# Attention of a one-core block kernel: the first low part of the next projection moves behind the join of the row maxima, and two row-maximum scores move ahead of a pair's first scores

## Chip, core and metric

One core of one Trainium2 chip. The metric is the device time of one execution in microseconds (us), median of several runs of the whole kernel.

## What is computed

Tokens x (4 x 1024, width 256) are normalised, go through causal differential attention with 8 heads and through a mixture of 16 experts (4 per token) plus a shared expert, and both results are added to x. What matters here is the attention of one pair (batch b, head h): two score matrices of 1024 x 1024, each with its own softmax, subtracted, times the values.

```
q, k = prep(q), prep(k)                       # two halves of 16 columns per head
scores = einsum('bhqd,bhkd->bhqk', q, k) / sqrt(16)
attn = softmax(scores + causal)
attn = attn[:, :8] - attn[:, 8:] * lambda
out = einsum('bhqk,bhkd->bhqd', attn, v)      # then a norm, and the product with wo
x = x + attention(xn) + ffn(xn)
```

## The kernel before, in words

The program has a part that projects and normalises tokens, a routing part, the attention (`attention`, from about 125 to 930 us of the profile) and the experts with the output (`feed_forward`). Each engine's program is written out by hand, in order; engines are coupled by semaphores alone. Nothing reorders the work but the text.

The attention runs over 32 pairs (NPAIR). In step n all engines do pair n's softmax and values and, for later pairs, the preparation:

- **Projection of pair n+3** (`project`, TensorE, L790): queries and keys of a pair, in two halves of 512 tokens, into the lower bank of `ps_s0` and of `ps_s1`. ScalarE rounds each half (`high_part`, `qk_hi`, L912), VectorE forms the rest (`low_part`, `qk_lo`, L958) and counts `lo_out`. SyncE then copies both into the stacked operand `stack` of that pair (`stack_pair`, 12 transfers, only when both halves are there).
- **Row maxima of pair n+1** (`side`, TensorE, L807; `side_maxima`, VectorE, L969 and L972): 24 parts, numbered 0 to 23 (NPART), are the untransposed scores in pieces of up to 512 columns. They go in turn to the two banks of `ps_x`, so part m waits until VectorE has reduced part m-2 (`side_max`). Masked parts are a custom instruction and an accumulator read (L969), the others a plain reduction (L972). Then `join_maxima` (L976) joins them, TensorE transposes the joined maxima (`turn_max`, L814) into `ps_x`'s second bank, `negate_max` (L981) writes them to `max_row`, and SyncE places that row in `stack` (`place_max`, L615).
- **Softmax of pair n** (`score`, L831, TensorE; `exp`, L919, ScalarE; `cut_diagonal`, L719, GpSimd): transposed scores of key block c = 0 to 7 and half h go to `ps_s0` and `ps_s1`; the placed row subtracts the maximum inside the product, so a pair's first `score` waits for `max_placed`. It waits for `lo_out` of pair n+2 too, since it overwrites the projection's bank. `score(c, h)` waits for the exponential two places back.
- **Values** (`value`, L847) accumulate in `ps_o` from the cut exponentials. Block 0 waits for `ob_done` of the pair before, since `ps_o` must have been read.
- **The way out of pair n-1 / n**: `copy_out` (VectorE, L987) copies `ps_o` when pair n's values are complete; in the next step `turn_out` (TensorE, L855) transposes the copy back into `ps_o`, and `combine` (VectorE, L993 to L1000; o_a, o_b) scales the two softmaxes.

TensorE's order within a step comes from three tables. SIDE gives for each block c how many parts stand before that block's two scores, behind them, and at the end of the block. PROJECT gives the quarter of the projection that a block carries (c = 4 to 7), VALUES the value products. `turn_out` stands at c = 0 behind the scores and the parts "behind" them; `turn_max` at the end of c = 6. VectorE goes through the parts in their order, with `combine` behind part 1, and then joins, negates, forms the second low half and copies out. Steps 0 to 28 project (29 of them); steps 29 and 30 have parts but no projection, step 31 neither.

```
for c in range(QB):
    before, behind, last = SIDE.get(c, (0, 0, 0))
    some(before)
    score(n, p, c, 0)
    score(n, p, c, 1)
    some(behind)
    if c == 0 and turns:
        turn_out(n - 1)
```

Of the kernel before, what the change touches and what calls it, by code (L numbers as in the profile page):

```python
# [49 lines left out]
NPART = len(PARTS)  # L50


SIDE = {0: (0, 2, 1), 1: (0, 1, 0), 2: (2, 2, 0), 3: (2, 2, 0), 4: (2, 0, 2), 5: (2, 0, 2), 6: (2, 0, 2)}
VALUES = {1: (0,), 2: (1,), 3: (2,), 4: (3,), 6: (4, 5), 7: (6, 7)}
PROJECT = {4: (0, 0), 5: (0, 1), 6: (1, 0), 7: (1, 1)}
LOW_AT = NPART - 4
NB = 3


def wait(eng, sem, count):  # L60

    if not isinstance(count, int) or count > 0:
        eng.wait_ge(sem, count)
# [447 lines left out]
def attention(nc, ctx, wqk, pair_weights, xT, xT_dram, v_all, ident, lam_sum, o_dram,  # L511
# [50 lines left out]
    def projection(n, half):  # L562

        if isinstance(n, int) and n < NB:
            return (ps_x, ps_s[0], ps_s[1])[n][:, half * GRP:(half + 1) * GRP]
        return ps_s[half][:, 0:GRP]
# [5 lines left out]
    def part_bank(n, m):  # L572
        bank = bank_of(n, m)
        if bank >= 2:
            return ps_o[:, (bank - 2) * GRP:(bank - 1) * GRP]
        return ps_x[:, bank * GRP:(bank + 1) * GRP]
# [204 lines left out]
    def _(pe):  # L781
# [76 lines left out]
        def step(n, p, sides=True, projects=True, turns=True):  # L858
            parts = iter(range(NPART) if sides else ())

            def some(count):
                for _, m in zip(range(count), parts):
                    side(n + 1, (p + 1) % NB, m)
# [4 lines that stand above are left out]
# [85 lines left out]
    @block.vector  # L953
    def _(dve):
        def low_part(n, half):
            cols = slice(half * GRP, (half + 1) * GRP)
            dve.wait_ge(hi_out, 2 * n + half + 1)
            nc.vector.tensor_tensor(qk_lo[:, cols], projection(n, half), qk_hi[:, cols].bitcast(F32), ALU.subtract  # L958
                                    ).then_inc(lo_out, 1)

        def side_maxima(n, p, m):
            h, i, k0, k1 = PARTS[m]
            dve.wait_ge(side_scores, NPART * n + m + 1)
            if k1 == (i + 1) * P:
                dve.sem_inc(part_seen, 1)
            width = k1 - k0
            out, part = part_max[:, p, h * QB + i, k0 // GRP:k0 // GRP + 1], part_bank(n, m)[:, 0:width]
            if k1 == (i + 1) * P:
                nc.vector.tensor_tensor_reduce(masked_part[:, m % 4, 0:width], part, mask[:, GRP - width:GRP], 1.0,  # L969
                                               -3e38, ALU.add, ALU.max, out).then_inc(side_max, 1)  # L970
            else:
                nc.vector.tensor_reduce(out, part, AX_X, ALU.max).then_inc(side_max, 1)  # L972

        def join_maxima(n, p):
            dve.wait_ge(side_max, NPART * (n + 1))
            nc.vector.tensor_reduce(row_max[:, p, :], part_max[:, p], AX_X, ALU.max).then_inc(max_joined, 1)  # L976

        def negate_max(n):
            dve.wait_ge(max_in_psum, n + 1)
            wait(dve, max_placed, 16 * n)  # L980
            nc.vector.tensor_scalar(max_row[:], ps_x[0:2 * QB, GRP:GRP + P], -1.0, None, ALU.mult  # L981
                                    ).then_inc(max_turned, 1)

        def copy_out(n):
            dve.wait_ge(pv_done, QB * (n + 1))
            wait(dve, o_turned, n)
            nc.vector.tensor_copy(o_raw[:], ps_o[:]).then_inc(o_copied, 1)  # L987

        def combine(n):

            turned = ps_o[:].rearrange("q (i f) -> q i f", f=P)
            dve.wait_ge(o_turned, n + 1)
            nc.vector.reciprocal(rden[:], turned[:, :, DH::2 * DH]).then_inc(rden_done, 1)  # L993
            dve.wait_ge(rden_done, n + 1)
            wait(dve, o_done, n)
            nc.vector.tensor_scalar(rlam[:], rden[:, :, 1], neg_lam[:, 0:1], None, ALU.mult).then_inc(rlam_done, 1)
            nc.vector.tensor_tensor(o_a[:], turned[:, :, 0:DH], rden[:, :, 0:1].broadcast_to([P, QB, DH]), ALU.mult
                                    ).then_inc(oa_done, 1)
            dve.wait_ge(rlam_done, n + 1)
            nc.vector.tensor_tensor(o_b[:], turned[:, :, 2 * DH:3 * DH],  # L1000
                                    rlam[:].unsqueeze(2).broadcast_to([P, QB, DH]), ALU.mult).then_inc(ob_done, 1)

        def step(n, p, sides=True, projects=True, turns=True):

            for m in range(NPART if sides else 0):
                side_maxima(n + 1, (p + 1) % NB, m)
                if m == 1 and turns:
                    combine(n - 1)
                if m == LOW_AT - 1 and projects:
                    low_part(n + 3, 0)  # L1010
            if sides:
                join_maxima(n + 1, (p + 1) % NB)
                negate_max(n + 1)
            elif turns:
                combine(n - 1)
            if projects:
                low_part(n + 3, 1)
            copy_out(n)

        nc.vector.memset(o_raw[STK:STK + 1, :], 1.0).then_inc(ones_a, 1)  # L1020

        nc.vector.memset(part_max[:], -3e38).then_inc(max_filled, 1)
        dve.wait_ge(max_filled, 1)
        dve.wait_ge(mask_1, 1)
        low_part(0, 0)
        low_part(0, 1)
        low_part(1, 0)
        low_part(1, 1)
        for m in range(NPART):
            side_maxima(0, 0, m)  # L1030
        join_maxima(0, 0)
        negate_max(0)
        low_part(2, 0)
        low_part(2, 1)

        dve.wait_ge(lam_a, 1)
        nc.vector.tensor_tensor(neg_lam[:], lam_exp[:, 1:2], lam_exp[:, 0:1], ALU.subtract).then_inc(lam_b, 1)
        dve.wait_ge(lam_b, 1)
        nc.vector.tensor_scalar(neg_lam[:], neg_lam[:], -L_INIT, None, ALU.add).then_inc(lam_b, 1)
        dve.wait_ge(lam_b, 2)  # L1040
        step(0, 0, turns=False)
        for n in range(1, TRIPS * NB + 1):
            step(n, n % NB)
        n = TRIPS * NB + 1

        step(n, n % NB)
        step(n + 1, (n + 1) % NB, projects=False)
        step(n + 2, (n + 2) % NB, projects=False)
        step(n + 3, (n + 3) % NB, sides=False, projects=False)
        combine(NPAIR - 1)  # L1050
# [555 lines left out]
```

## Time and profile before

| what | value |
|---|---|
| median of 3 runs | 1370.1 us (1369.67 to 1370.65) |
| profiled execution's own time | 1371.85 us |
| its span, first to last instruction | 1370.1 us |
| TensorE busy, share of the span | 1210.9 us, 88% |
| VectorE / ScalarE / GpSimd busy | 866.9 / 608.3 / 488.8 us |
| mean granted TensorE clock | 0.959 of full speed |

A matmul's end is modelled, so busy times of back-to-back matmuls overlap a little; their starts say more than their ends. "PEld" is TensorE's loading of the stationary operand, which can run beside a matmul. A row of a timeline gives the start, the duration from first start to last end of the merged instructions, and in brackets the idle time of that engine before and what ended it.

### The profile page before, as it was taken

Reading aid. Unit: us, or ns where it says so; the run is one execution under the profiler, and the core shown is the slowest. Engines: PE = TensorE matmul, PEld = TensorE weight load, DVE = VectorE, ACT = ScalarE, POOL = GpSimd, SP = SyncE. Lnnn points to the kernel's source line nnn. Section 1 sums busy time; section 2 is a strip of 40 time slices with the busy share of each in tenths; the row PEclk is TensorE's granted clock in tenths of the full one; section 3 lists DMA queues with packets and bytes.
Section 4 is the critical chain, followed back from the end, with each engine's and each line's share of the span. In section 5 each row is a group of like instructions: output and inputs, shape, how many; then the busy total and the mean of one; then the engine's idle time right before and its main releaser. Section 6 shows DMA issues by size and latency. Waiting matters only on the chain. (4 is left out here: it accounts for less than half of the span.)

```text
span 1370.1 us, 22552 instructions
## 1 busy us (share of the span) xinstructions
PE 1210.9 (88%) x6756; PEld 829.6 (61%) x6756; DVE 866.9 (63%) x2312; ACT 608.3 (44%) x1061; POOL 488.8 (36%) x929
## 2 busy tenths in 40 slices
PE   5527999999999999999999999982998999999985
PEld 4514555555555555555555555442898999888874
DVE  7675666666666666666666666635555555488786
ACT  3204444444444444444444444444666666544431
POOL 0011344444344344443443543430000000377775
PEclk9857999999999999999999999995999999999998
DMA  5406335345344354353453443574455555356763
GB/s 171 149 13 168 101 97 148 91 112 138 86 122 125 86 141 107 97 144 92 115 133 86 130 117 82 141 211 163 155 170 169 170 179 177 106 173 219 249 202 104
DMA packets 155780, 186.34 MB, mean 136 GB/s; under 512 B 50192, under 2 KB 115216, under 8 KB 154640
## 3 DMA queue, kind: packets, MB, share of 16 engines
q1 hardware_dynamic: 142608, 149.24, 39.2%
q0 software_dynamic: 13056, 35.67, 8.1%
q8 instruction: 59, 0.97, 0.3%
q14 instruction: 57, 0.47, 0.1%
HBM read 73.43 MB, written 60.82 MB: 98 GB/s over the span
## 5 line engine op out<-in xcount | busy, mean ns | idle before, releaser
L919 ACT ACTIVATE probs<-ps_s 128x512 f32<-128x512 f32 (+7 forms) x512 | 305.4, 648 | 441.0 <-PE ps_s L831 440.9
L847 PE MATMUL ps_o<-probs,v_ones 128*64 128x512 f32 (+3 forms) x1536 | 292.5, 501 | 2.5 <-POOL probs L719 1.3
L719 POOL TENSOR_SCALAR_AFFINE_SELECT probs<-probs 128x128 f32<-128x128 f32 x512 | 146.7, 294 | 393.4 <-ACT probs L919 388.9
L969 DVE CUSTOM_DVE_ANT_0 masked_part<-ps_x,mask 128x128 bf16<-128x128 f32 x504 | 235.9, 484 | 68.1 <-PE ps_x L807 67.9
L807 PE MATMUL ps_x<-stack 96*128 96x128 f32 x756 | 251.8, 396 | 25.7 <-DVE part_max L972 21.9
L972 DVE TENSOR_REDUCE part_max<-ps_x 128x1 f32<-128x512 f32 x252 | 173.9, 690 | 133.2 <-PE ps_x L807 125.8
L807 PEld LDWEIGHTS ps_x<-stack 96*128 96x128 f32 x756 | 133.5, 190 | 195.0 <-DVE part_max L969 101.2
L1190 POOL DMA_INDIRECT picked<-slot_results,rows x128 | 132.4, 1034 | 299.3 <-DMA slot_results<-ys 255.5
L831 PE MATMUL ps_s<-stack 97*128 97x512 f32 (+3 forms) x768 | 195.0, 362 | 18.1 <-DMA stack<-max_row 15.3
L847 PEld LDWEIGHTS ps_o<-probs,v_ones 128*64 128x64 f32 x1536 | 93.7, 136 | 113.9 <-issue 79.2
L831 PEld LDWEIGHTS ps_s<-stack 97*128 97x128 f32 x768 | 125.6, 191 | 45.7 <-DMA stack<-max_row 22.8
L742 POOL DMA_INDIRECT slot_tokens<-token,token_rows x128 | 126.5, 988 | 47.7 <-issue 44.3
L1535 PE MATMUL ps_h<-we_hi,xs_hi 128*128 x288 | 91.1, 316 | 14.7 <-issue 14.7
L790 PE MATMUL ps_s<-xT,wq_hi 128*128 128x512 f32 x248 | 98.7, 402 | 3.2 <-POOL wq_lo L725 3.2
L1466 PE MATMUL ps_h<-xg,we_hi 128*128 128x512 f32 x256 | 87.4, 403 | 0.0
L1535 PE MATMUL ps_h<-w_lo_all,xs_hi 128*128 x288 | 82.5, 287 | 0.0
L1535 PE MATMUL ps_h<-we_hi,xs_lo 128*128 x288 | 81.8, 284 | 0.0
L1391 DVE TENSOR_TENSOR gT_lo<-ps_c,gT_hi 128x256 fp32r<-128x256 f32 x72 | 30.5, 424 | 67.4 <-ACT gT_hi L1257 67.3
L958 DVE TENSOR_TENSOR qk_lo<-ps_s,qk_hi 128x512 fp32r<-128x512 f32 x62 | 42.5, 688 | 47.7 <-ACT qk_hi L912 47.7
L1535 PEld LDWEIGHTS ps_h<-we_hi,xs_hi 128*128 128x128 f32 x288 | 55.4, 192 | 24.9 <-issue 22.8
L1370 DVE SCALAR_TENSOR_TENSOR res<-picked,gate,res 128x256 f32<-128x256 f32 x128 | 52.0, 477 | 11.6 <-DMA picked<-slot_results,rows 11.6
L1263 ACT ACTIVATE ys<-ps_y 128x512 f32<-128x512 f32 x72 | 43.0, 597 | 31.0 <-PE ps_y L1555 31.0
(186 smaller groups left out, 1947.6 us busy)
## 6 DMA issues: line engine op xcount, KB each, us to landing
stack<-qk_hi SPq DMA_DIRECT2D x256, 128.0 KB
xs<-slot_tokens SPq DMA_DIRECT2D x72, 256.0 KB, 2.9
slot_results<-ys SPq DMA_DIRECT2D x72, 256.0 KB, 2.0
stack<-qk_lo SPq DMA_DIRECT2D x128, 128.0 KB
tokens_turned<-xT SPq DMA_DIRECT2D x32, 256.0 KB, 3.5
xg<-tokens_turned SPq DMA_DIRECT2D x8, 1024.0 KB, 8.0
x_in<-in_L_attn_x SPq DMA_DIRECT2D x8, 512.0 KB, 4.2
wq_raw<-in_L_attn_wqk SPq DMA_DIRECT2D x32, 128.0 KB, 3.2
```

The lines of the kernel that those rows point to most:

```text
L719: pool.affine_select(out=probs[:, at, q0:q0 + P], in_=probs[:, at, q0:q0 + P], compare_op=ALU.is_ge, fill=0.0, base=0, pattern=[[1, P]], c ...
L742: pool.indirect_dma_start(out=slots, out_offset=bass.IndirectOffsetOnAxis(ap=token_rows[:, p, k:k + 1].bitcast(U32), axis=0), in_=token[:, ...
L790: last = nc.tensor.matmul(projection(n, half), w[:, c, :], xt[:, c, bass.ds((n // NH) * S + half * GRP, GRP)], start=(c == 0 and i == 0), ...
L807: last = nc.tensor.matmul(part_bank(n, m)[:, 0:k1 - k0], stack[0:STK, p, Q[h], i * P:(i + 1) * P], stack[0:STK, p, K[h], k0:k1], start=Tru ...
L831: last = nc.tensor.matmul(ps[:, q0:q1], stack[0:STK + 1, p, K[h], c * P:(c + 1) * P], stack[0:STK + 1, p, Q[h], q0:q1], start=True, stop=True)
L847: last = nc.tensor.matmul(ps_o[h * 64:(h + 1) * 64, q0:q1], v_ones[:, p, c, :], probs[:, at, first:first + q1 - q0], start=(c == 0), stop= ...
L919: nc.scalar.activation(probs[:, at, q0:q1], ps_s[h][:, c * P:S], ACT.Exp, scale=SCALE).then_inc(exped, 1)
L969: nc.vector.tensor_tensor_reduce(masked_part[:, m % 4, 0:width], part, mask[:, GRP - width:GRP], 1.0, -3e38, ALU.add, ALU.max, out).then_i ...
L972: nc.vector.tensor_reduce(out, part, AX_X, ALU.max).then_inc(side_max, 1)
L1190: pool.indirect_dma_start(out=picked[:, u % 2, j, k], out_offset=None, in_=slot_out, in_offset=bass.IndirectOffsetOnAxis(ap=rows[:, at:at ...
L1466: last = nc.tensor.matmul(ps_h[e % 2][:, i, :], w[:, E + e, at:at + H], xg[:, g % 2, a, c, :], start=(k == 1), stop=(k == 3 * DC))
L1535: last = nc.tensor.matmul(ps_hs(i)[:, j], a[:, i % 2, j, c], w[:, mine, span].rearrange("p e n -> p (e n)"), start=(k == 1), stop=(k == 3 ...
```

## The change

Two edits. The table SIDE puts parts 0 and 1 of pair n+1 ahead of the two scores of block 0, where they stood behind them; part 2 stays at the end of the block. And VectorE's first low half of pair n+3 moves from between parts 19 and 20 to between `join_maxima` and `negate_max`. No instruction is added or removed.

```
-SIDE = {0: (0, 2, 1), 1: (0, 1, 0), 2: (2, 2, 0), 3: (2, 2, 0), 4: (2, 0, 2), 5: (2, 0, 2), 6: (2, 0, 2)}
+SIDE = {0: (2, 0, 1), 1: (0, 1, 0), 2: (2, 2, 0), 3: (2, 2, 0), 4: (2, 0, 2), 5: (2, 0, 2), 6: (2, 0, 2)}
...
-LOW_AT = NPART - 4
...
                 side_maxima(n + 1, (p + 1) % NB, m)
                 if m == 1 and turns:
                     combine(n - 1)
-                if m == LOW_AT - 1 and projects:
-                    low_part(n + 3, 0)
             if sides:
                 join_maxima(n + 1, (p + 1) % NB)
+                if projects:
+                    low_part(n + 3, 0)
                 negate_max(n + 1)
```

VectorE at the end of a step, from part 19 on, before. A masked part is two rows of L969; the numbers in `ps_s0` and `ps_s1` tell the halves of the projection apart:

```order
L969 ISA masked_part,part_max<-ps_x,mask 128x256 [waits side_scores]
L969 ISA part_max 128x1
L958 TENSOR_TENSOR qk_lo<-ps_s0,qk_hi 128x512 [waits hi_out]
L972 TENSOR_REDUCE part_max<-ps_x 128x1 [waits side_scores]
L969 ISA masked_part,part_max<-ps_x,mask 128x384 [waits side_scores]
L969 ISA part_max 128x1
L972 TENSOR_REDUCE part_max<-ps_x 128x1 [waits side_scores]
L969 ISA masked_part,part_max<-ps_x,mask 128x512 [waits side_scores]
L969 ISA part_max 128x1
L976 TENSOR_REDUCE row_max<-part_max 128x16 [waits side_max]
L981 TENSOR_SCALAR max_row<-ps_x 16x128 [waits max_placed,max_in_psum]
L958 TENSOR_TENSOR qk_lo<-ps_s1,qk_hi 128x512 [waits hi_out]
```

The same place in the changed kernel, where each line number is one lower:

```order
L968 ISA masked_part,part_max<-ps_x,mask 128x256 [waits side_scores]
L968 ISA part_max 128x1
L971 TENSOR_REDUCE part_max<-ps_x 128x1 [waits side_scores]
L968 ISA masked_part,part_max<-ps_x,mask 128x384 [waits side_scores]
L968 ISA part_max 128x1
L971 TENSOR_REDUCE part_max<-ps_x 128x1 [waits side_scores]
L968 ISA masked_part,part_max<-ps_x,mask 128x512 [waits side_scores]
L968 ISA part_max 128x1
L975 TENSOR_REDUCE row_max<-part_max 128x16 [waits side_max]
L957 TENSOR_TENSOR qk_lo<-ps_s0,qk_hi 128x512 [waits hi_out]
L980 TENSOR_SCALAR max_row<-ps_x 16x128 [waits max_placed,max_in_psum]
L957 TENSOR_TENSOR qk_lo<-ps_s1,qk_hi 128x512 [waits hi_out]
```

The low half from `ps_s0` now stands between the join and the negation; parts 20 to 23 follow part 19 directly.

TensorE where one step ends and the next begins, from the last value products on, before:

```order
L847 MATMUL ps_o<-probs,v_ones 64x128 [waits cut]
L847 MATMUL ps_o<-probs,v_ones 64x128
L831 MATMUL ps_s0<-stack 128x512 [waits exped,lo_out,max_placed]
L831 MATMUL ps_s0<-stack 128x512
L831 MATMUL ps_s1<-stack 128x512 [waits exped,lo_out]
L831 MATMUL ps_s1<-stack 128x512
L807 MATMUL ps_x<-stack 128x128 [waits stacked]
L807 MATMUL ps_x<-stack 128x256 [waits max_turned]
L855 MATMUL ps_o<-ident,o_raw 128x128 [waits o_copied]
L855 MATMUL ps_o<-ident,o_raw 128x128 x7
L807 MATMUL ps_x<-stack 128x384 [waits side_max]
L831 MATMUL ps_s0<-stack 128x384 [waits exped]
```

And in the changed kernel:

```order
L846 MATMUL ps_o<-probs,v_ones 64x128 [waits cut]
L846 MATMUL ps_o<-probs,v_ones 64x128
L806 MATMUL ps_x<-stack 128x128 [waits stacked]
L806 MATMUL ps_x<-stack 128x256 [waits max_turned]
L830 MATMUL ps_s0<-stack 128x512 [waits exped,lo_out,max_placed]
L830 MATMUL ps_s0<-stack 128x512
L830 MATMUL ps_s1<-stack 128x512 [waits exped,lo_out]
L830 MATMUL ps_s1<-stack 128x512
L854 MATMUL ps_o<-ident,o_raw 128x128 [waits o_copied]
L854 MATMUL ps_o<-ident,o_raw 128x128 x7
L806 MATMUL ps_x<-stack 128x384 [waits side_max]
L830 MATMUL ps_s0<-stack 128x384 [waits exped]
```

The two short products into `ps_x` (parts 0 and 1) stand ahead of the four products of block 0, and the transposes of L855 (L854 now) follow those directly.

## Rows read from the trace of the kernel before

**Rows 1.** The page's first section: busy time of each engine.

```profile
PE 1210.9 (88%) x6756; PEld 829.6 (61%) x6756; DVE 866.9 (63%) x2312; ACT 608.3 (44%) x1061; POOL 488.8 (36%) x929
```

**Rows 2.** Busy time and granted clock of one step: span, engines (instructions), PEclk, DMA.

```profile
502.55:527.66 25.11, 23.96 (x119) 13.53 (x118) 16.35 (x49) 11.03 (x19) 11.53 (x25) 1.00 0.45 117
```

**Rows 3.** The same view of a short stretch of step 29.

```profile
877.50:880.50 3.00, 3.00 (x11) 0.82 (x10) 0.92 (x4) 0.00 (x0) 0.00 (x0) 0.56 0.00 0
```

**Rows 4.** Groups by line from 155 to 855 us: TensorE's parts and scores.

```profile
L807 PE MATMUL ps_x<-stack 96*128 96x512 f32 (+3 forms) x670 | 220.6, 392 | 18.7 <-DVE part_max L972 18.7
...
L831 PE MATMUL ps_s<-stack 97*128 97x512 f32 (+3 forms) x668 | 167.1, 358 | 12.5 <-DMA stack<-max_row 12.5
```

**Rows 5.** Timeline of TensorE: parts 20 to 23, values, maxima's transpose.

```profile
498.45 0.78 PE L807 MATMUL ps_x<-stack 96*128 96x512 f32 x2 [0.67 <-DVE part_max L972]
500.01 0.95 PE L807 MATMUL ps_x<-stack 96*128 96x512 f32 x2
...
500.89 1.72 PE L847 MATMUL ps_o<-probs,v_ones 128*64 128x512 f32 x8
502.55 0.28 PE L814 MATMUL ps_x<-ident,row_max 128*16 128x128 f32 x1
```

**Rows 6.** Timeline of the load queue there: part 23's load.

```profile
500.46 0.19 PEld L807 LDWEIGHTS ps_x<-stack 96*128 96x128 f32 x1 [0.29 <-DVE part_max L969]
```

**Rows 7.** Timeline of VectorE there: first low half, parts 21 and 22, join, negation.

```profile
498.65 0.69 DVE L958 TENSOR_TENSOR qk_lo<-ps_s,qk_hi 128x512 fp32r<-128x512 f32 x1
...
500.32 0.08 DVE L969 DVE_READ_ACCUMULATOR2_ANT part_max<- 128x1 f32 x1
500.52 0.69 DVE L972 TENSOR_REDUCE part_max<-ps_x 128x1 f32<-128x512 f32 x1
...
501.88 0.19 DVE L976 TENSOR_REDUCE row_max<-part_max 128x16 f32<-128x32 f32 x1
502.86 0.28 DVE L981 TENSOR_SCALAR max_row<-ps_x 16x128 fp32r<-16x128 f32 x1 [0.79 <-PE ps_x L814]
```

**Rows 8.** Timeline of step 30, without projection: the same place.

```profile
900.94 0.78 PE L807 MATMUL ps_x<-stack 96*128 96x512 f32 x2 [0.66 <-DVE part_max L972]
...
902.56 0.08 DVE L969 DVE_READ_ACCUMULATOR2_ANT part_max<- 128x1 f32 x1
902.70 0.19 PEld L807 LDWEIGHTS ps_x<-stack 96*128 96x128 f32 x1 [0.29 <-DVE part_max L969]
...
903.12 0.20 PEld L847 LDWEIGHTS ps_o<-probs,v_ones 128*64 128x64 f32 x4 [0.24 <-POOL probs L719]
```

**Rows 9.** Timeline behind it, all engines: placed row, second low half, copy, scores.

```profile
503.17 0.53 SPq L615 DMA_DIRECT2D stack<-max_row  x1
...
503.68 0.87 PE L847 MATMUL ps_o<-probs,v_ones 128*64 128x256 f32 x8
...
504.42 0.69 DVE L958 TENSOR_TENSOR qk_lo<-ps_s,qk_hi 128x512 fp32r<-128x512 f32 x1 [1.28 <-ACT qk_hi L912]
504.99 1.20 PE L831 MATMUL ps_s<-stack 97*128 97x512 f32 x4 [0.44 <-DMA stack<-max_row]
505.03 1.21 DVE L987 COPY o_raw<-ps_o 128x1024 f32<-128x1024 f32 x1
...
506.03 0.39 PE L807 MATMUL ps_x<-stack 96*128 96x128 f32 x2
506.29 1.09 PE L855 MATMUL ps_o<-ident,o_raw 128*128 128x128 f32 x8
```

**Rows 10.** Timeline further on: second scores of block 1, part 3, value block 0.

```profile
507.75 0.30 PEld L831 LDWEIGHTS ps_s<-stack 97*128 97x128 f32 x2 [0.16 <-ACT probs L919]
...
508.19 0.41 DVE L1000 TENSOR_TENSOR o_b<-ps_o,rlam 128x256 f32<-128x256 f32 x1
508.27 0.39 PE L807 MATMUL ps_x<-stack 96*128 96x512 f32 x1
...
508.67 0.23 PEld L847 LDWEIGHTS ps_o<-probs,v_ones 128*64 128x64 f32 x4 [0.45 <-issue]
```

More of the change, by code:

```diff
@@ L50 @@
 NPART = len(PARTS)
-SIDE = {0: (0, 2, 1), 1: (0, 1, 0), 2: (2, 2, 0), 3: (2, 2, 0), 4: (2, 0, 2), 5: (2, 0, 2), 6: (2, 0, 2)}
+SIDE = {0: (2, 0, 1), 1: (0, 1, 0), 2: (2, 2, 0), 3: (2, 2, 0), 4: (2, 0, 2), 5: (2, 0, 2), 6: (2, 0, 2)}
 VALUES = {1: (0,), 2: (1,), 3: (2,), 4: (3,), 6: (4, 5), 7: (6, 7)}
 PROJECT = {4: (0, 0), 5: (0, 1), 6: (1, 0), 7: (1, 1)}
-LOW_AT = NPART - 4
 NB = 3
@@ L1008, in step @@
                     combine(n - 1)
-                if m == LOW_AT - 1 and projects:
-                    low_part(n + 3, 0)
             if sides:
                 join_maxima(n + 1, (p + 1) % NB)
+                if projects:
+                    low_part(n + 3, 0)
                 negate_max(n + 1)
```

## The prediction

> **What bounds the kernel now.** I read the page's busy shares first: TensorE is busy for 88% of the span [rows 1]. Then one step of the attention by itself: from one transpose of the maxima to the next it takes 25.11 us, TensorE is busy for 23.96 of them at a granted clock of 1.00, and no other engine passes 17 [rows 2]. So a step costs what TensorE's queue takes, plus the 1.15 us in which it stands. The groups by line name two of these places: 18.7 us before the row-maximum parts, for VectorE, and 12.5 us before the scores, for the placed row of maxima, both over 28 steps [rows 4]. The timelines show where. The 0.67 us before part 20 is the first [rows 5]; nothing in the change removes it, since part 20 waits for part 18, which is reduced ahead of the low half. The second is the wait before the pair's first scores [rows 9].
>
> A third cost shows as spacing, not as a wait. Parts 22 and 23 take 0.95 us for two matmuls, and the values follow only at 500.89 [rows 5]. Part 23's load starts at 500.46 [rows 6], 0.06 behind the end of part 21's accumulator read at 500.40 [rows 7]. VectorE was late there because the low half, 498.65 to about 499.25, stood ahead of parts 20 and 21 [rows 7].
>
> **The low half off the parts' path.** Step 30 has no projection, so it shows parts 20 to 23 without a low half. There part 21's read ends 1.70 us behind part 20's matmul (902.64 against 900.94), part 23's load starts at 1.76, and the values' load at 2.18 [rows 8]. With the low half, the load of part 23 comes at 500.46 - 498.45 = 2.01 and the values at 2.44 [rows 5, 6]. The difference is 0.25 for the load and 0.26 for the values. The projection still holds part 22 at 500.01 and part 23 behind it; one 512-column part later is about 500.24, and part 21's release now comes at 500.15, so both floors agree with 0.25. I take **0.25 us a step** for the values: they begin at 500.64 and the transpose of the maxima at 502.30, which comes straight behind the values. The join does not hold it: it ends at 502.07 [rows 7].
>
> **The low half between join and negation.** It was ready long before (nothing waited at 498.65), so it starts at 502.07, behind the join, and lasts 0.69. The transposed maxima could be negated at 502.30 + 0.31 = 502.61 (before: 502.86 behind 502.55) [rows 5, 7]. How soon does a next instruction start behind a low half? The second one shows it: 504.42, and the copy at 505.03, 0.61 later [rows 9]. That gives a negation at 502.68. The bounds are 502.61 (no cost) and 502.86, as before, if it ends at 502.76 and the next needs another tenth; I take 502.68, since it is the same instruction. The negation is then 0.18 earlier, and so is SyncE's transfer, which is issued 0.31 behind it, and the first score: 504.99 becomes 504.81 [rows 9].
>
> What hangs on the first low half is the next pair's first score (`lo_out`): done at 502.76, needed at 504.81, slack 2 us. The stacking transfers wait for the second low half, which isn't later. SyncE's queue gets nothing new and nothing changes place in it; GpSimd's is untouched.
>
> **Parts 0 and 1 ahead of the first scores.** They cost TensorE 0.26 us (506.03 to 506.29) [rows 9]. The values end at 503.68 + 0.87 = 504.55, now 504.30; the two parts fill 504.30 to 504.56, the scores start at 504.81. So they hide in the wait for the placed row, with 0.25 to spare; without that cover they would cost 0.26 ahead of the exponentials. The two waits they bring to the head of the queue are met: part 0's operand was stacked a step ago, and part 1's `max_turned` comes with the negation at about 502.97. VectorE reduces them only behind its copy, as now, and the combination behind part 1 still waits for the transposes.
>
> **What this is worth together.** Two paths met at the transposes of `turn_out` at 506.29 [rows 9]. On TensorE's: scores 1.04, then the two parts. On VectorE's: the copy, from 505.03, ended at 506.24. Now the scores end at 504.81 + 1.04 = 505.85, with nothing behind them. The second low half follows ScalarE, which follows the projection, 0.25 earlier, so the copy ends at 505.99 and the transposes start at 506.04: 0.25 gained. Value block 0 starts 0.07 behind o_b's end (508.60, then 508.67) [rows 10] and moves to 508.42. The other way to it is score block 1: its second load waits for the exponential (507.75, now 507.57), part 3 moves from 508.27 to 508.09 and lasts some 0.23 in the queue: 508.32. It doesn't hold. From there all waits are on work that has moved as well, so a step keeps its **0.25 us**.
>
> The low half alone would get less: with the parts behind the scores the transposes start at 504.81 + 1.04 + 0.26 = 506.11, a gain of 0.18. The table alone gets nothing: the copy still ends at 506.24.
>
> **The sum.** 29 steps project: 29 x 0.25 = 7.25 us. Steps 29 and 30 have only the table's part; there the copy isn't the last, so I put half of the 0.26 on each, together 0.26. That is **7.5 us**. The experts' part starts when the attention ends and moves with it. Against the profiled execution's own time, 1371.85 us, this gives 1364.35; that execution was 1.75 above the median of the runs, so the median goes from 1370.1 to **1362.6 us**. A measurement of this kernel can tell about 0.2%, 2.7 us, from no change.
>
> The per-step bounds: if the negation comes at 502.86 as before, the first score stays at 504.99, part 3 at 508.27 and value block 0 at 508.50, a gain of 0.17: 4.9 us in 29 steps, or 1365.2. At the top, the load of part 22 matters. It starts at about 499.99 only when part 20 is released; freed earlier it could hide, as the loads of other matmuls do. One load is 0.19 [rows 6].
>
> That is where a rule meets the rows. In the rows a load whose matmul waits does not start before the release (part 23's, 0.06 behind it). The Trainium skill (TensorE: Matmul & The Clock Gate, section "Step-by-step: what each phase is for") says that the load of the next stationary operand is pulled ahead of matmuls in flight. Step 30 speaks against a further gain from it: the spacing of 0.42 from part 23's load to the values' stays without any low half [rows 8]. I keep 0.25 and make the rest a rival.
>
> **Rivals.**
>
> *More than forecast.* Part 22's load hides and everything behind it moves as well: 0.25 + 0.19 = 0.44 a step, 12.8 us, 1357.3. Against it: part 23's release binds, not part 22's start. Chance 0.05.
>
> *The wait only moves to the placed row.* The negation sits behind the low half, and the time to the first score grows by what the values have gained. If the negation came at 503.03, the first scores at 505.16, value block 0 would be at 508.67, where it is now: no gain, 1370.1. It needs a low half 0.35 slower than the 0.61 between two starts. For it: the negation's chain (transfer, scores, exponentials) has no other slack. Against it: all durations of this instruction in the rows are 0.69. Chance 0.08.
>
> *The clock.* The place is the value products behind part 23. In step 29 the granted clock there was 0.56 for 3.00 us [rows 3], between its two levels of 1.2 and 2.4 GHz, right after TensorE had stood three times for VectorE without a projection to fill in. That costs 3.00 x 0.44 = 1.3 us. If moving the parts made this happen in projecting steps too, 6 steps would eat the gain and each further one cost 1.3; in all 29 it would be 37.7 - 7.5, or 1400. The Trainium skill (same page, section "A second HAM failure mode: psum-queue depth-cycling") says that short idle spells between groups of matmuls, from cycling through PSUM banks, can make the clock oscillate; two alternating banks are this kernel's pattern. The trace does not bear it out where the projection is: the clock is 1.00 [rows 2], and the change makes TensorE's standing shorter. Chance 0.04.
>
> *It doesn't do what it says.* The written order shows both moves, so this has no chance of its own.
>
> **The numbers.** Forecast (0.17 to 0.33 a step) 0.83, more 0.05, no gain 0.08, slower by the clock 0.04. The range takes the bounds 0.13 to 0.33 a step with 1.3 us for one step of low clock more or less: 1359 to 1367. Faster by over 0.2% 0.88, within it 0.08, slower 0.04.
>
> **What would show it.** Step by step in the new profile: part 23's load about 1.76 behind part 20's matmul, not 2.01; the low half right behind the join, and the negation 0.61 behind its start; parts 0 and 1 between the values and the first scores, with TensorE still waiting some 0.25 for the placed row; the transposes right behind the copy; a step of 24.86 us instead of 25.11. The forecast is wrong if a step doesn't shorten although part 23 is earlier (then look at the negation and the placed row), or if the granted clock in projecting steps falls below 1.00.

## The result

The changed kernel takes 1365.10 us (median of 9 runs, 1361.95 to 1366.96), the kernel before 1373.03 in 9 runs on the same chip (1369.67 to 1377.23): ratio 0.9946, 95% interval 0.9930 to 0.9962. By the ratio that is 0.54%, or 7.4 us, faster (its interval is 5.2 to 9.6 us; the two medians differ by 7.9); 7.5 were forecast. The predicted 1362.6 started from the three runs shown then, whose 1370.1 lies at the low end of the nine, so the measured time is 2.5 us higher while the difference fits.

The profiled execution after took 1366.96 us, its span was 1365.2, and the mean granted clock 0.957 of full speed.

The page's first section, and below it one step from transpose to transpose of the maxima (columns as in [rows 2]), after:

```profile
PE 1215.2 (89%) x6756; PEld 826.7 (61%) x6756; DVE 865.7 (63%) x2312; ACT 608.2 (45%) x1061; POOL 488.4 (36%) x929
```

```profile
498.85:523.71 24.86, 24.04 (x119) 13.45 (x118) 16.32 (x50) 11.03 (x19) 11.49 (x25) 1.00 0.46 118
```

The step of [rows 2] took 25.11 us with TensorE busy for 23.96. Now it takes 24.86 with 24.04, so by this view TensorE stands for 0.82 us instead of 1.15. That smaller number is not the gain: experiments 1 and 2 show the same step of 24.87 with 1.16 us of standing, and 0.82 us of standing in a step of 25.11. A matmul's end is modelled, and time lost between the starts of matmuls can count as busy (parts 22 and 23: 0.95 us before, 0.69 now), so the gain has to be read from starts.

Groups by line of the same stretch of the attention (155 to 848 us) as in [rows 4], after:

```profile
L806 PE MATMUL ps_x<-stack 96*128 96x512 f32 (+3 forms) x670 | 216.4, 392 | 18.7 <-DVE part_max L971 18.7
...
L830 PE MATMUL ps_s<-stack 97*128 97x512 f32 (+3 forms) x668 | 167.5, 358 | 1.7 <-DMA stack<-max_row 0.9
```

The 18.7 us before the parts stay, as the prediction said. The 12.5 us before the scores have become 1.7, because parts 0 and 1 now fill that wait. This too is the table's doing and not the gain: with the low half alone the row still has 12.9 us in the same stretch.

The end of one step, timeline of all engines, after. It answers to [rows 5] to [rows 10]; the transpose of the maxima at 498.85 is the one that stood at 502.55 before:

```profile
495.01 0.78 PE L806 MATMUL ps_x<-stack 96*128 96x512 f32 x2 [0.66 <-DVE part_max L971]
496.34 0.19 PEld L806 LDWEIGHTS ps_x<-stack 96*128 96x128 f32 x1
496.57 0.69 PE L806 MATMUL ps_x<-stack 96*128 96x512 f32 x2
496.63 0.08 DVE L968 DVE_READ_ACCUMULATOR2_ANT part_max<- 128x1 f32 x1
496.77 0.19 PEld L806 LDWEIGHTS ps_x<-stack 96*128 96x128 f32 x1 [0.24 <-DVE part_max L968]
...
497.19 0.20 PEld L846 LDWEIGHTS ps_o<-probs,v_ones 128*64 128x64 f32 x4 [0.24 <-POOL probs L718]
...
498.34 0.19 DVE L975 TENSOR_REDUCE row_max<-part_max 128x16 f32<-128x32 f32 x1
498.45 0.68 DVE L957 TENSOR_TENSOR qk_lo<-ps_s,qk_hi 128x512 fp32r<-128x512 f32 x1
498.85 0.28 PE L813 MATMUL ps_x<-ident,row_max 128*16 128x128 f32 x1
499.16 0.28 DVE L980 TENSOR_SCALAR max_row<-ps_x 16x128 fp32r<-16x128 f32 x1
...
500.78 0.49 PE L806 MATMUL ps_x<-stack 96*128 96x128 f32 x2
501.29 0.76 PEld L830 LDWEIGHTS ps_s<-stack 97*128 97x128 f32 x4 [0.22 <-DMA stack<-max_row]
501.30 1.20 PE L830 MATMUL ps_s<-stack 97*128 97x512 f32 x4
501.32 1.22 DVE L986 COPY o_raw<-ps_o 128x1024 f32<-128x1024 f32 x1
...
502.59 0.86 PEld L854 LDWEIGHTS ps_o<-ident,o_raw 128*128 128x128 f32 x8 [0.53 <-DVE o_raw L986]
...
504.49 0.42 DVE L999 TENSOR_TENSOR o_b<-ps_o,rlam 128x256 f32<-128x256 f32 x1
504.97 0.23 PEld L846 LDWEIGHTS ps_o<-probs,v_ones 128*64 128x64 f32 x4 [0.45 <-issue]
```

How to read it: take two zero points. Behind **part 20's matmul** (495.01) part 23's load comes 1.76 us later (496.77) and the values' load 2.18 (497.19); before it was 2.01 and 2.44. Behind **the transpose of the maxima** (498.85) nothing has moved: negation +0.31, first scores +2.45 (2.44 before), transposes of `turn_out` +3.74 (as before), value block 0 +6.12 (as before). So the gain is made between part 20 and the values, and all that follows the maxima keeps its distance. The low half starts 0.11 behind the start of the join and is over in time for the negation.

**Where the profiled microseconds went.** First to last transpose of the maxima: 781.08 us before, 774.10 after, 6.98 less. Between the last transpose and the experts' start (first ScalarE rounding of expert weights) it is 28.50 before (904.78 to 933.28) and 30.93 after (897.62 to 928.55): 2.43 lost again in step 31. A window of after there:

```profile
901.00:905.00 4.00, 4.00 (x14) 3.51 (x15) 0.23 (x1) 1.94 (x2) 1.56 (x4) 0.50 0.98 292
```

And of before, inside the same step (it starts 7 us later):

```profile
908.00:912.00 4.00, 3.69 (x20) 2.51 (x22) 1.22 (x5) 3.16 (x4) 2.03 (x5) 1.00 1.02 310
```

TensorE's granted clock was at its lower level, 0.50 (1.2 GHz of 2.4), for 4 us, where before it was 1.00. A second profile of the same changed kernel (experiment 3) has this step at 1.00 and a low stretch in step 30:

```profile
896.00:898.00 2.00, 2.00 (x6) 0.62 (x7) 1.51 (x4) 0.00 (x0) 0.09 (x1) 0.50 0.00 0
...
901.00:905.00 4.00, 2.80 (x18) 1.94 (x16) 1.81 (x4) 1.97 (x3) 2.44 (x4) 1.00 0.74 197
```

There the last transpose to the experts' start takes 28.15 us, and the span is 1360.8. So the 2.43 us are seen in one execution of the changed kernel and not in the other. The experts' part is 436.8 us before, 436.65 after and 433.4 in that second profile. This is why the normal steps (25.08 to 25.15 us before, 24.84 to 24.89 after) say more than spans.

### The profile page after: what moved, and what is told of

It is laid out like the page before. It is cut to its first block and busy times, and to the rows that moved or that the text cites. A ratio compares the mean times of both kernels' runs of the same rounds, so it can differ in the third digit from the quotient of the medians.

```text
span 1365.2 us, 22553 instructions
## 1 busy us (share of the span) xinstructions
PE 1215.2 (89%) x6756; PEld 826.7 (61%) x6756; DVE 865.7 (63%) x2312; ACT 608.2 (45%) x1061; POOL 488.4 (36%) x929
## 5 line engine op out<-in xcount | busy, mean ns | idle before, releaser
L806 PE MATMUL ps_x<-stack 96*128 96x128 f32 x756 | 247.6, 396 | 25.7 <-DVE part_max L971 21.9
L1369 DVE SCALAR_TENSOR_TENSOR res<-picked,gate,res 128x256 f32<-128x256 f32 x128 | 52.0, 479 | 12.5 <-DMA picked<-slot_results,rows 12.5
```

The source lines that it names most:

```text
L806: last = nc.tensor.matmul(part_bank(n, m)[:, 0:k1 - k0], stack[0:STK, p, Q[h], i * P:(i + 1) * P], stack[0:STK, p, K[h], k0:k1], start=Tru ...
```

## The experiments

All ratios are against the kernel before on the same chip, with 95% intervals; its own medians in the three groups were 1372.48 (1 to 4), 1373.20 (5 to 8) and 1373.97 us (9, 10).

**1 to 3. Each part alone, and both.** The theory: the low half alone gains 0.18 us a step, since parts 0 and 1 behind the scores then bind; the table alone gains nothing.

Only the low half:

```
-                if m == LOW_AT - 1 and projects:
-                    low_part(n + 3, 0)
             if sides:
                 join_maxima(n + 1, (p + 1) % NB)
+                if projects:
+                    low_part(n + 3, 0)
```

> The changed kernel with the old table: only the low half moves behind the join. Theory P (the prediction's): the placed row sets the first scores 0.18 us a step earlier and parts 0 and 1, still behind the scores, eat into it; 0.18 a step, a step of 24.93 us, 5.2 us in all. Theory Q (from the profile after, where the negation comes 0.31 us behind the transpose of the maxima exactly as before, and the first scores 2.44 behind it as before): everything behind part 23 simply moves by 0.25, and the old order of scores, parts and transposes still meets the copy; a step of 24.86 us, 7.2 us in all, as much as with the table. Theory R (the table earns the gain): a step of 25.1 us.

Measured: 0.9953 [0.9935, 0.9971], 1367.83 us, step 24.87. Around the transposes (its maxima's transpose is at 549.88):

```profile
552.33 1.20 PE L830 MATMUL ps_s<-stack 97*128 97x512 f32 x4 [0.45 <-DMA stack<-max_row]
552.35 1.22 DVE L986 COPY o_raw<-ps_o 128x1024 f32<-128x1024 f32 x1
553.37 0.39 PE L806 MATMUL ps_x<-stack 96*128 96x128 f32 x2
553.62 1.09 PE L854 MATMUL ps_o<-ident,o_raw 128*128 128x128 f32 x8
```

The first scores stand at +2.45 and the transposes at +3.74, where they are with both parts. The low half alone gives the whole 0.25 of a step, not 0.18. The step from that transpose on:

```profile
549.88:574.75 24.87, 23.71 (x120) 13.53 (x118) 16.43 (x50) 11.03 (x19) 11.47 (x25) 1.00 0.46 117
```

Only the table:

```
-SIDE = {0: (0, 2, 1), 1: (0, 1, 0), ...
+SIDE = {0: (2, 0, 1), 1: (0, 1, 0), ...
```

> The kernel before with the new table: only parts 0 and 1 move ahead of the first scores. Theories P and Q: nothing, a step of 25.11 us, since the transposes wait for the copy; TensorE's 0.26 us of parts turns into a wait for the copy of about 0.25. Theory R: the parts leave the path, a step of 24.86 us, 7 us in all.

Measured: 0.9988 [0.9977, 0.9998], 1371.75 us, step 25.12. The same place (its transpose is at 552.59):

```profile
554.52 0.50 PE L807 MATMUL ps_x<-stack 96*128 96x128 f32 x2
555.04 1.20 PE L831 MATMUL ps_s<-stack 97*128 97x512 f32 x4
555.06 1.22 DVE L987 COPY o_raw<-ps_o 128x1024 f32<-128x1024 f32 x1
556.33 0.86 PEld L855 LDWEIGHTS ps_o<-ident,o_raw 128*128 128x128 f32 x8 [0.52 <-DVE o_raw L987]
```

The two parts leave the path between scores and transposes, and TensorE's load queue then stands 0.52 us for the copy. Nothing is gained in a step. The step from that transpose on:

```profile
552.59:577.70 25.11, 24.29 (x119) 13.46 (x117) 16.27 (x49) 11.03 (x19) 11.47 (x25) 1.00 0.46 116
```

From first to last transpose of the maxima this profile has 781.17 us, the kernel before 781.08. The interval of the runs ends just short of 1 (0.9998), but 0.1% is less than a measurement here can tell.

Both, the changed kernel once more:

> The changed kernel once more beside the others on the same chip. All theories: 0.9946 of the time before within 0.2%, a step of 24.86 us.

Measured: 0.9937 [0.9919, 0.9954], 1365.12 us, step 24.87. The median is 2.7 us below that of the low half alone, but the intervals overlap, and in the profiles the stretch from first to last transpose is the same (774.97 us here, 775.15 there). Whether the table is worth a microsecond or two outside the steps is not shown.

**4. The low half behind the negation.** If the low half delayed the negation by 0.07, putting it behind should gain that.

```
                 join_maxima(n + 1, (p + 1) % NB)
+                negate_max(n + 1)
                 if projects:
                     low_part(n + 3, 0)
-                negate_max(n + 1)
```

> The changed kernel with the low half behind the negation in place of ahead of it: VectorE's queue is join, negation, low half, low half, copy. Theory P (the low half delays the negation by some 0.07 us and the placed row binds): the first scores come up to 0.07 earlier, but the copy binds, so still 24.86 us a step. Theory Q (the low half is over before the transposed maxima arrive and costs the negation nothing): the negation 0.31 behind the transpose as in the changed kernel, a step of 24.86 us. If the placed row were what binds, this kernel would be faster than the changed one by up to 2 us.

Measured: 0.9942 [0.9920, 0.9965], 1365.97 us, step 24.87. Its timeline:

```profile
549.91 0.28 PE L813 MATMUL ps_x<-ident,row_max 128*16 128x128 f32 x1
550.23 0.28 DVE L980 TENSOR_SCALAR max_row<-ps_x 16x128 fp32r<-16x128 f32 x1 [0.64 <-PE ps_x L813]
550.44 0.67 DVE L957 TENSOR_TENSOR qk_lo<-ps_s,qk_hi 128x512 fp32r<-128x512 f32 x1
```

The negation comes 0.32 behind the transpose, as with the low half in between (0.31). The low half costs the negation nothing: VectorE's 0.64 us of waiting for the transpose take it whole. It is this distance that tells, not the step: by the expectation the copy would have kept the step at 24.86 in either case.

**5. The low half twice, behind the join.** This measures how much room there is. The first result goes into a spare tile that nobody reads.

```
+            if twice:
+                nc.vector.tensor_tensor(qk_spare[:], projection(n, half), qk_hi[:, cols]..., ALU.subtract)
             nc.vector.tensor_tensor(qk_lo[:, cols], projection(n, half), qk_hi[:, cols]..., ALU.subtract)
...
-                    low_part(n + 3, 0)
+                    low_part(n + 3, 0, twice=True)
                 negate_max(n + 1)
```

> The changed kernel with the moved low half formed twice (once into a tile that nothing reads), so that VectorE carries a second 0.6 us between join and negation. Theory Q (everything behind the transpose of the maxima is fixed by it; the low half costs nothing while it is over 0.31 behind the transpose; the placed row has a slack of 0.25 at the transposes and some 0.17 at value block 0): the negation comes about 0.79 behind the transpose of the maxima in place of 0.31, the first scores 0.48 later, value block 0 0.31 later; a step of 25.17 us, 9 us more than the changed kernel. If VectorE's place there were free, nothing changes; if the placed row had no slack, 0.48 a step, 14 us.

Measured: 1.0001 [0.9989, 1.0014], 1372.76 us, step 25.22.

```profile
528.92 0.68 DVE L959 TENSOR_TENSOR qk_spare<-ps_s,qk_hi 128x512 fp32r<-128x512 f32 x1
529.33 0.28 PE L814 MATMUL ps_x<-ident,row_max 128*16 128x128 f32 x1
529.51 0.68 DVE L961 TENSOR_TENSOR qk_lo<-ps_s,qk_hi 128x512 fp32r<-128x512 f32 x1
530.11 0.27 DVE L984 TENSOR_SCALAR max_row<-ps_x 16x128 fp32r<-16x128 f32 x1
...
532.23 1.20 PE L831 MATMUL ps_s<-stack 97*128 97x512 f32 x4 [0.48 <-DMA stack<-max_row]
...
535.82 0.20 PEld L847 LDWEIGHTS ps_o<-probs,v_ones 128*64 128x64 f32 x4 [0.36 <-issue]
```

Now the negation is at +0.78 instead of +0.31, the first scores at +2.90 instead of +2.45, value block 0 at +6.49 instead of +6.12: of the 0.60 added, some 0.13 fit. Of the other 0.47 the chain through the placed row passes 0.45 on to the first scores, 0.37 to value block 0 and 0.35 to the step. This is the rival "the wait only moves to the placed row", made to happen. The mechanism exists, and its threshold lies beyond one low half.

**6. The low half twice, in its old place.** Kernel before, the same duplication between parts 19 and 20.

```
                 if m == LOW_AT - 1 and projects:
-                    low_part(n + 3, 0)
+                    low_part(n + 3, 0, twice=True)
```

> The kernel before with the low half between parts 19 and 20 formed twice. Theory Q (that place is on the path: part 23 waits for part 21, and the values, the transpose and all behind follow): the full 0.60 us of the second one, a step of 25.71 us, 17 us more than before, since the idle time that swallowed part of the first one is used up. If only some 0.25 of a low half were exposed there each time: 25.36 us, 7 us.

Measured: 1.0170 [1.0138, 1.0202], 1400.95 us (1387.21 to 1403.68 in the five runs compared). A normal step is 25.72, 0.61 more than 25.11: here the added instruction costs its full distance from start to start. That makes 29 x 0.61 = 17.7 us. The profiled execution is the slowest of the five, 1403.68; from first to last transpose of the maxima it has 811.56 us against 781.08, 30.48 more. Most of the rest is in 6 steps of about 27.3 us, two groups of three in a row. One of them, a window and TensorE's timeline:

```profile
409.20:412.30 3.10, 3.10 (x11) 0.88 (x10) 0.93 (x4) 0.00 (x0) 0.00 (x0) 0.56 0.00 0
```

```profile
408.01 1.27 PE L808 MATMUL ps_x<-stack 96*128 96x512 f32 x2 [0.41 <-DVE part_max L976]
...
409.21 3.05 PE L848 MATMUL ps_o<-probs,v_ones 128*64 128x512 f32 x8
```

The value products take 3.05 us where they took 1.72 [rows 5], at a granted clock of 0.56: the low clock of [rows 3], in a projecting step. Each such step costs 1.6 us, together 9.6; the 3.2 us still missing lie mostly in the first and the last interval (29.01 against 27.30, 26.28 against 24.33). The low clock came with a new wait: 0.41 us ahead of part 22, in every step, besides the 0.67 ahead of part 20. A normal step here has TensorE busy for 24.14 of its 25.72 us, so it stands for 1.58 instead of 1.15. The second rule cited in the prediction, that short idle spells from cycling through PSUM banks can make the clock oscillate (the Trainium skill, TensorE: Matmul & The Clock Gate, "A second HAM failure mode: psum-queue depth-cycling"), fits these six steps. That the wait is the cause is not shown: in the other steps from the second to the 29th, with the same waits, the clock is 1.00, as it is in all of these steps of every other kernel here.

**7 and 8. The copy in two halves.** In the changed kernel TensorE's load queue stands 0.53 us for the copy; the scores ahead of it take 1.04 [rows 9], so the transposes could start 0.25 earlier. `ps_o`'s first bank is complete after four of the eight groups of values, so its copy can run between the negation and the second low half.

```
 def turn_out(n):
-    pe.wait_ge(o_copied, n + 1)
+    pe.wait_ge(o_copied, 2 * (n + 1))
...
-    nc.vector.tensor_copy(o_raw[:], ps_o[:]).then_inc(o_copied, 1)
+    nc.vector.tensor_copy(o_raw[:, GRP:S], ps_o[:, GRP:S]).then_inc(o_copied, 1)
...
+def copy_first(n):
+    dve.wait_ge(pv_done, QB * n + QB // 2)
+    wait(dve, o_turned, n)
+    nc.vector.tensor_copy(o_raw[:, 0:GRP], ps_o[:, 0:GRP]).then_inc(o_copied, 1)
```

> The changed kernel with the copy of ps_o in two halves: the first bank, whose values are complete after key block 3, is copied between negation and second low half, where VectorE stands for 1.27 us; the second bank behind the low half as before. Theory Q (the transposes wait for the copy, and the table has made room on TensorE): they come 0.25 earlier, straight behind the scores; value block 0 gains 0.17, since the exponentials then bind; a step of 24.69 us, 5 us less than the changed kernel. If the copy did not bind: no change, 24.86.

Measured: 0.9944 [0.9931, 0.9957], 1364.59 us, step 24.76; two steps take 25.20 and 25.50. Its timeline:

```profile
523.38 0.28 PE L813 MATMUL ps_x<-ident,row_max 128*16 128x128 f32 x1
523.90 0.67 DVE L990 COPY o_raw<-ps_o 128x512 f32<-128x512 f32 x1
526.86 1.04 PE L854 MATMUL ps_o<-ident,o_raw 128*128 128x128 f32 x8
528.58 0.30 PEld L830 LDWEIGHTS ps_s<-stack 97*128 97x128 f32 x2 [0.48 <-ACT probs L918]
529.42 0.20 PEld L846 LDWEIGHTS ps_o<-probs,v_ones 128*64 128x64 f32 x4 [0.37 <-issue]
```

The transposes stand at +3.48 instead of +3.74, but value block 0 only at +6.04 instead of +6.12: the second scores of block 1 wait 0.48 us for an exponential, and that chain goes back to the placed row. So the 0.26 are gained up to the transposes, and 0.08 are left at value block 0. A step gains 0.11 where 0.17 was expected, because that chain binds first.

The two long steps have a cause in the trace: the placed row arrives late. It takes 2.27 and 2.56 us from issue to arrival where it takes 1.82 elsewhere, which is 0.45 and 0.74 more, and the steps are 0.44 and 0.74 longer. The second of them:

```profile
623.02 0.53 SPq L614 DMA_DIRECT2D stack<-max_row  x1
...
625.59 1.20 PE L830 MATMUL ps_s<-stack 97*128 97x512 f32 x4 [0.76 <-DMA stack<-max_row]
```

The same with the old table (parts 0 and 1 behind the scores), where the two parts should now bind:

```
-SIDE = {0: (2, 0, 1), ...
+SIDE = {0: (0, 2, 1), ...
```

> The same split copy with the old table (parts 0 and 1 behind the first scores). Theory Q: TensorE's scores and parts end where the copy ended, so the split brings nothing, a step of 24.87 us; the table is worth its 0.17 a step only once the copy is out of the way. If parts 0 and 1 were of no weight: the same as with the new table.

Measured: 0.9941 [0.9926, 0.9957], 1365.84 us, step 24.78. The transposes do stand later (its maxima's transpose is at 524.48), yet value block 0 doesn't:

```profile
528.19 1.04 PE L854 MATMUL ps_o<-ident,o_raw 128*128 128x128 f32 x8
530.03 0.42 DVE L1003 TENSOR_TENSOR o_b<-ps_o,rlam 128x256 f32<-128x256 f32 x1
530.52 0.22 PEld L846 LDWEIGHTS ps_o<-probs,v_ones 128*64 128x64 f32 x4 [0.37 <-issue]
```

That is +3.71 and +6.04: value block 0 now starts 0.07 behind the end of o_b, and in experiment 7 it was the exponentials that set the same place. The expected 24.87 misses: the table is worth 0.02 us a step even when the copy is out of the way.

**9. Block 5's parts ahead.** The largest wait left is the one before the parts (18.7 us). Parts 18 and 19 stand at the end of block 5; moved up, directly behind that block's two scores, the chain of parts 16 to 20 should run closer together.

```
-... 5: (2, 0, 2), ...
+... 5: (2, 2, 0), ...
```

> The changed kernel with the table's entry for block 5 at (2, 2, 0) in place of (2, 0, 2): parts 18 and 19 stand ahead of the projection's quarter, which then fills TensorE's 0.67 us wait ahead of part 20. Theory Q (the chain of parts, reductions and the transpose of the maxima is on the path of every step): part 18 waits some 0.3 us for part 16, part 20 comes 0.2 us earlier in the step; 24.66 us a step, 6 us less than the changed kernel. If TensorE's total of work alone counted, the wait would only move: 24.86. The granted clock could fall if the wait ahead of part 18 falls together with others: then single steps of over 26 us.

Measured: 0.9923 [0.9906, 0.9940], 1362.61 us, step 24.75. Parts 16, 18 and 20:

```profile
516.48 0.56 PE L806 MATMUL ps_x<-stack 96*128 96x512 f32 x2
...
517.77 0.62 PE L806 MATMUL ps_x<-stack 96*128 96x512 f32 x2 [0.33 <-DVE part_max L971]
...
519.05 0.78 PE L806 MATMUL ps_x<-stack 96*128 96x512 f32 x2
```

Part 20 follows part 16 by 2.57 us; in the changed kernel by 2.66 (492.35 to 495.01). Of the forecast 0.20 a step 0.12 came. Parts 16 to 18 and 18 to 20 now stand 1.29 and 1.28 us apart: that is one round of product and reduction each, with TensorE waiting 0.33 us for VectorE in the first.

**10. Both gains.** Experiment 7 with block 5 as in 9.

> The same entry for block 5 together with the copy in two halves. Theory Q: both gains add, since one lies ahead of the transpose of the maxima and the other behind it; 24.56 us a step, 9 us less than the changed kernel, about 0.988 of the time before. If the two work on the same wait: as the better one alone.

Measured: 0.9889 [0.9872, 0.9906], 1358.51 us (1356.73 to 1359.23), step 24.65, clock 0.962. Three steps take 25.40, 25.13 and 25.08 us; in these the placed row took 2.57, 2.31 and 2.26 us to arrive.

The two gains (0.11 and 0.12) add, since they lie on different stretches of the step. At 1.1% below the kernel before it is the fastest measured here, and it leaves out no work.

## Why the prediction was right, and where it was not

- **The low half off the parts' path: right.** Part 23's load at 1.76 and the values' load at 2.18 behind part 20, as read from step 30 [rows 8], against 2.01 and 2.44. Experiment 1 shows that this part alone makes the shorter step; experiment 6 shows the same dependence the other way round.
- **The low half between join and negation: mis-sized.** 0.07 us of delay for the negation was taken; it is 0.00. The forecast started the low half at the join's modelled end (502.07 in [rows 7]), 0.23 ahead of the transpose. It starts 0.40 ahead (498.45 against 498.85): the join itself comes 0.09 earlier against the transpose than taken, and the low half starts 0.11 behind the join's start and not its 0.19. With 0.60 from start to start VectorE is free at 499.05, and the transposed maxima come at 499.16. Experiment 4 confirms it: with the low half moved behind, the negation comes at +0.32 and no earlier. The 0.13 that fitted in experiment 5 are about this 0.11.
- **The term that followed from it** was wrong too: the first scores gain 0.25, not 0.18, so the low half alone gains all 0.25, not 0.18 (experiment 1). The forecast for both parts did not depend on it, since 0.25 was already set by the values.
- **The table: right for the step, without worth.** It hides in the wait for the placed row and gains nothing alone (experiment 2); with the low half moved it adds nothing either (24.87 with and without), and 0.02 with the copy split (experiment 8).
- **The copy binds the transposes: right** (0.53 us of waiting for it in the load queue).
- **Steps 29 and 30: not borne out.** Half of 0.26 us each was put on them. The last three intervals between transposes are 25.44, 26.02 and 24.33 us before and 25.19, 25.99 and 24.36 after; the first of these holds step 28, which projects. The two others give 0.00 together. With the table alone they take 50.33 us together against 50.35 (experiment 2), with a low stretch of the clock in step 29 as before. Where that stretch falls elsewhere they take 51.23 or 49.88 (experiments 1 and 4), so a term of 0.26 is far below what an execution adds or takes there. The sum of the attention is 6.98 in the profiled execution against 7.25 for 29 steps; one step of 25.17, whose placed row took 2.23 us to arrive instead of 1.82, makes up for that difference.
- **How near the sum came is in part luck.** The 7.5 holds 0.26 that no run shows, and the measured 7.4 has an interval of 5.2 to 9.6. What is borne out closely is the 0.25 a step.
- **More than forecast (part 22's load): didn't happen.** The load now is pulled ahead (496.34, while its matmul starts at 496.57), as the rule of the Trainium skill says (TensorE: Matmul & The Clock Gate, "Step-by-step: what each phase is for"), but the matmul still starts 1.56 behind part 20, as before, since the projection holds TensorE. Part 23's load, whose matmul has to wait, still starts only behind the read that frees its bank (496.77 against 496.71). So the rule holds where the release is early, and not where it is late; neither moved the sum.
- **The wait moves to the placed row: didn't happen**, and experiment 5 gives its threshold: one low half fits, a second one doesn't.
- **The clock: no projecting step was hit** in the changed kernel but the first, which has 0.84 before and 0.83 after. Experiment 6 shows that the rival was placed and priced nearly right (1.3 us a stretch forecast, 1.6 a step measured), in a kernel that stands longer in each step than either of the two. The reason given against it, shorter standing, does not come from the low half: with it alone TensorE stands as long as before (1.16 us, experiment 1), and the clock is 1.00 all the same.

Open: why the clock falls in runs of some steps and not in others of the same shape, and why the placed row takes 2.0 to 2.7 us in a few steps.

## What to carry to other kernels

Where two engines alternate over two buffers, an unrelated instruction in the follower's queue costs what exceeds its idle time: here the first cost 0.25 of its 0.60 us, a second one all of it (0.61). Put it where that engine waits for another anyway, and measure the room there by doubling it. Of two paths that end together, shortening one gives nothing, so run each part of a combined change alone: here one edit made the whole gain of a step.

## What was new about the hardware

- An instruction of VectorE starts before the one ahead of it has ended by the profile: starts stand 0.60 to 0.61 us apart for 0.68 to 0.69-us instructions, and the low half starts 0.11 us behind the start of a 0.19-us reduction. Where the next instruction needed the tile just written, it started behind the end: the reciprocal of the denominators ran from 503.72 to 503.98 in the changed kernel, the product that needs it came at 504.02. So for independent instructions in this engine's queue one adds distances between starts, not durations.
- The granted clock fell to a mean of 0.56 for 3 us in 6 steps of a kernel in which TensorE waits another 0.41 us for VectorE in each step (experiment 6), and to 0.50 for 4 us in the last step of one execution of the changed kernel, but not of the other.
- The small transfer of the placed row took 1.81 to 1.83 us from issue to arrival in 29 of 32 cases of the changed kernel, and 2.23, 2.27 and 2.71 in the others. A late row makes its step longer: by 0.30 us for 0.41 in the changed kernel, and by as much as the delay in experiments 7 and 10.
